# Three moves of small work between VectorE, GpSimd and ScalarE in a fused attention and expert kernel

## The diff under test

Three things are moved. (1) In chunk 0, `early_w1(1)` goes behind the second accumulation, and the sixth sum of unit 1 goes behind the first one. (2) Of unit 0's ten sums GpSimd does four between its norms and three right behind them; the last three go to VectorE, sum 7 behind the second weight tile's maximum, 8 and 9 behind the scale of the hidden values. (3) From tile 11 on ScalarE takes the high half of an earlier tile between a tile's squares and their logarithm.

```diff
@@ gpsimd
-                if t is not None and TILES - 6 <= t < TILES - 1:
+                if t is not None and TILES - 6 <= t < TILES - 2:
                     token_form(t - (TILES - 6))
-            for n in range(5, 8):
-                token_form(n)
-            pool.wait_ge(l_ready, TOPK)
-            for n in range(8, 10):
+            for n in range(4, 7):
                 token_form(n)
@@ scalar, variance_and_inverse
                     nc.scalar.activation(junk, xa[:, t, :], ACT.Square,
                                          bias=nm[:, t:t + 1], accum_out=ssq[:, t:t + 1]).then_inc(sq_done, 1)
+                if t is not None and t > TILES - 6:
+                    high(t - (LAG_HIGH - LAG_RESIDUAL))
                 if u is not None:
@@ scalar, the steps
-                if at(s, LAG_HIGH) is not None:
+                if at(s, LAG_HIGH) is not None and not (at(s, LAG_RESIDUAL) is not None
+                                                        and at(s, LAG_RESIDUAL) > TILES - 6):
                     high(at(s, LAG_HIGH))
@@ vector
-            def token_form(n):
-
-                wait(dve, xf2_ready, n - (n in (1, 4)))
-                out, plus, minus, op = form_sum(1, n)
-                nc.vector.tensor_tensor(out, plus, minus, op).then_inc(xf2_ready, 1)
+            def token_form(k, n):
+
+                done = (xf_ready, xf2_ready)[k]
+                wait(dve, done, n - (n in (1, 4)))
+                out, plus, minus, op = form_sum(k, n)
+                nc.vector.tensor_tensor(out, plus, minus, op).then_inc(done, 1)
@@ vector, start
                 for f in range(1, FT):
                     bound_tile(f)
+                    if f == 1:
+                        token_form(0, 7)
                     low_w1(0, 0, f - 1)
@@
                 scales(HID, HID + 1, 0, HID + 1).then_inc(de_ready, 1)
+                for n in range(8, 10):
+                    token_form(0, n)
                 dve.wait_ge(d_w2, 16)
@@ vector, plain
                 begin_down(0, 0, 0)
-                for n in range(6):
-                    token_form(n)
+                for n in range(5):
+                    token_form(1, n)
                 collect(0, 0, 0, 0)
+                token_form(1, 5)
                 up_low(0, 0, 1, 0)
+                collect(0, 0, 0, 1)
                 early_w1(1)
-                collect(0, 0, 0, 1)
                 up_low(0, 0, 1, 1)
@@
                 for n in range(6, 10):
-                    token_form(n)
+                    token_form(1, n)
```

## The program it belongs to

```python
    x = x + _wkv(time_decay, time_first, _layernorm(x), ctx)      # (8, 256, 512), a scan over 256 steps
    x = x + _ffn(_layernorm(x), gate_w, w1, b1, w2, b2)

    # _ffn, on 2048 tokens of width 512
    router_logits = x @ gate_w.T                                   # 8 experts
    _, sel = jax.lax.top_k(router_logits.sum(axis=0), 2)           # two experts for all tokens
    rw = jax.nn.softmax(router_logits[:, sel], axis=1)
    h = jax.nn.gelu(jnp.einsum('nd,kdf->knf', x, w1[sel]) + b1[sel][:, None, :])   # 2048 wide
    y = jnp.einsum('knf,kfd->knd', h, w2[sel]) + b2[sel][:, None, :]
    out = jnp.einsum('nk,knd->nd', rw, y)
```

## The kernel as it stood

| what | value |
|---|---|
| time, median of 3 | 762.71 us |
| the profiled execution, its own time | 761.74 us |
| its span in the profile | 760.0 us |
| TensorE busy | 700.2 us (92%) |
| VectorE busy | 499.5 us (66%) |
| ScalarE busy | 391.5 us (52%) |
| GpSimd busy | 98.0 us (13%) |
| chain that ended last, by engine | TensorE 81%, VectorE 9%, ScalarE 3%, issue 3%, GpSimd 1%, DMA 1% |

### One profiled run, no edit

How to read it: one execution, slowest core, us unless ns; L and a number is a source line. 1 busy time by engine, 2 the same in 40 slices (tenths; PEclk the granted TensorE clock), 3 DMA queues, 4 the chain that set the end, 5 groups by cost and what they waited for, 6 DMA issues and landing times.

```text
span 760.0 us, 9771 instructions
## 1 busy us (share of the span) xinstructions
PE 700.2 (92%) x3362; PEld 339.8 (45%) x3362; DVE 499.5 (66%) x837; ACT 391.5 (52%) x632; POOL 98.0 (13%) x112
## 2 busy tenths in 40 slices
PE   3466579989999999999999999999999999999998
PEld 2355454434444444444444444444444444444443
DVE  6999966997765665576556655665576556544443
ACT  5679866826546544644365445544454456334430
POOL 2455481201100200020001000010002000000000
PEclk9997669999999999999999999999999999999999
DMA  9300005201100300030002000110011000000112
GB/s 317 129 1 0 1 1 160 90 1 56 55 1 1 111 0 1 2 110 1 1 1 97 14 1 0 65 47 0 0 55 55 0 0 0 1 0 1 56 68 98
DMA packets 17108, 30.44 MB, mean 40 GB/s; under 512 B 800, under 2 KB 2984, under 8 KB 17072
## 3 DMA queue, kind: packets, MB, share of 16 engines
q1 hardware_dynamic: 16896, 29.89, 11.2%
q10 hardware_dynamic: 176, 0.09, 0.0%
HBM read 25.78 MB, written 4.19 MB: 39 GB/s over the span
## 4 chain that ended last, share of the span: by engine, by line
PE 81%; DVE 9%; ACT 3%; issue 3%; DMA 1%; POOL 1%; SPq 0%; DVEq 0%; ACTq 0%; POOLq 0%
PE ps L1552 14%; PE ps L1553 14%; PE ps L1554 14%; PE ps L1578 11%; PE ps L1580 11%; PE ps L1582 11%; DVE arena_t L912 2%; DMA xa<-in_x_dram 1%; DVE arena_t L922 1%; DVE ps L904 1%; PE ps L1493 1%; PE ps L1494 1%; PE ps L1495 1%; DVE arena_y L1110 1%; DVE bn L877 1%
## 5 line engine op out<-in xcount | busy, mean ns | idle before, releaser
L1552 PE MATMUL ps<-arena_y,arena_v 128*128 128x512 f16 x512 | 194.1, 379 | 2.7 <-DVE xa L1241 2.7
L1553 PE MATMUL ps<-arena_y,arena_v 128*128 128x512 f16 x512 | 194.0, 379 | 0.0
L1554 PE MATMUL ps<-arena_y,arena_v 128*128 128x512 f16 x512 | 194.0, 379 | 0.0
L1291 DVE SCALAR_TENSOR_TENSOR arena_v<-arena_t,scale,arena_v 128x512 f16<-128x512 f32 x112 | 86.5, 772 | 118.2 <-ACT arena_v L818 118.2
L1241 DVE SCALAR_TENSOR_TENSOR xa<-ps,rwd,xa 128x512 f32<-128x512 f32 x128 | 95.7, 748 | 66.7 <-PE ps L1554 66.1
L814 ACT ACTIVATE arena_t<-arena_t,bias,gsc 128x512 f32<-128x512 f32 x84 | 68.2, 812 | 100.6 <-DVE arena_t L1327 53.2
L818 ACT ACTIVATE arena_v<-arena_t,scale 128x512 f16<-128x512 f32 x112 | 81.1, 724 | 4.9
L1552 PEld LDWEIGHTS ps<-arena_y,arena_v 128*128 128x128 f16 x512 | 50.1, 98 | 63.9 <-DVE xa L1241 3.1
L1554 PEld LDWEIGHTS ps<-arena_y,arena_v 128*128 128x128 f16 x512 | 50.1, 98 | 60.4
L1553 PEld LDWEIGHTS ps<-arena_y,arena_v 128*128 128x128 f16 x512 | 50.1, 98 | 60.0
L581 POOL TENSOR_TENSOR arena_s<-stage 128x512 f32<-128x512 f32 x7 | 8.9, 1271 | 370.3 <-DMA stage<-in_L_ffn_w_dram 344.9
(11 more groups left out here) (218 smaller groups left out, 1129.8 us busy)
## 6 DMA issues: line engine op xcount, KB each, us to landing
stage<-in_L_ffn_w_dram SPq DMA_DIRECT2D x15, 1024.0 KB, 5.2
arena_v<-in_ctx_dram SPq DMA_DIRECT2D x4, 1024.0 KB, 14.0
out_dram<-xa SPq DMA_DIRECT2D x16, 256.0 KB, 2.0
xa<-in_x_dram SPq DMA_DIRECT2D x3, 1024.0 KB, 12.0
xa<-in_x_dram SPq DMA_DIRECT2D x4, 256.0 KB, 3.4
stage<-in_L_ffn_w_dram SPq DMA_DIRECT2D x4, 256.0 KB, 3.7
b2b<-in_L_ffn_b_dram SPq DMA_DIRECT2D x2, 256.0 KB, 7.0
b1rows<-in_L_ffn_b_dram ACTq DMA_DIRECT2D x1, 64.0 KB
```

The costliest lines, as they stand in the source:

```text
L1291: nc.vector.scalar_tensor_tensor(hl[:, n, f, :], g32[:, slot, :], scale[:, par, HID:HID + 1], hh[:, n, f, :], ALU.mult, ALU.subtract).then ...
L1552: nc.tensor.matmul(psB[t], hid_h, w2h[:, par, f, :], start=(f == 0), stop=False)
L1553: nc.tensor.matmul(psB[t], hid_h, w2l[:, par, f, :], start=False, stop=False)
L1554: last = nc.tensor.matmul(psB[t], hid_l, w2h[:, par, f, :], start=False, stop=(f == FT - 1))
```

## Forecast, written ahead of the run

The last norm behind GpSimd's token sum bounds the attention tail; TensorE, with one 2.66 us hole, bounds the expert part. Gains of 2.6 + 0.5 - 0.3 = 2.8 us make 759.9 us, range 759.0 to 761.2 us.

## Timing with the edit

Faster: a run takes 0.54% less time than it did.

After the change the kernel takes 758.15 us (median of 6 runs, 757.57 to 759.16), against 762.46 us before (6 runs, 761.69 to 762.71): 4.31 us less, a ratio of 0.9946 with a 95% interval of 0.9933 to 0.9958. The profiled executions took 758.23 us (span 756.4) and 761.74 us (span 760.0), so the two traces differ by 3.6 us. The profiled execution of the kernel before lies at the low end of its runs, and that turns out to matter.

A forecast was written before the change was run, and what follows sets the result against it.

The forecast's parts named there:

- the first term of the sum: First down product, chunk 0: TensorE's 2.66 us wait before tile 3 nearly all comes back, taken as 2.6 us.
- The tail: Last steps of the attention part: 0.4 us gained from the token sum taken out ahead of GpSimd's last norm.
- ScalarE's order: Tail of the attention part: perhaps 0.1 us gained from ScalarE's changed order, its work per step staying the same.
- The sums moved to VectorE: Expert part: sums 8 and 9 cost VectorE about 1.4 us; waits absorb part, leaving about 0.7 us of delay.
- The new stall: Before tile 3 of the second down product: TensorE likely stalls 0.2 to 0.5 us, as VectorE runs later.
- GpSimd's share in the routing: Routing: freed GpSimd contention is worth little, as ScalarE and TensorE's token forms set the end there.

## Afterwards

### Why the prediction was right in its direction and too small in its size

The forecast was 759.9 us in a range of 759.0 to 761.2 us; the kernel takes 758.15 us. The direction and the place were right, the gain of 4.31 us was forecast as 2.8 us (counted from 762.71 us, where the kernel before takes 762.46 us by six runs).

**The main cause** of the gain is TensorE's idle time in chunk 0, where tile 3 of the first down product waited for VectorE to accumulate tile 1 out of the PSUM bank that both use. On VectorE that accumulation stood behind the maximum over the next weight. With that order changed alone in the kernel before, the kernel took 758.83 us, 3.55 us less than the 762.38 us beside it. With that order alone undone in the kernel after, it took 763.04 us, no faster than the kernel before.

**The step that failed** is the first term of the sum: "nearly all of the 2.66 us comes back", taken as 2.6 us. The idle time did come back whole (2.8 us, from the matmul due at 154.32 to the one at 157.13), but it was not the hole's whole price. Behind the hole TensorE's granted clock can fall from 1.00 to 0.50, from 2.4 to 1.2 GHz. It did so in the trace with the order undone: after a hole of 2.67 us and three matmuls at full pace, eight matmuls came every 0.43 us instead of 0.22 us, 1.7 us lost. It did not in the trace of the kernel before, whose profiled execution (761.74 us) was among its quickest, so the forecast had no row that showed it. Ten matmuls that nobody reads, put into the hole, tell the two costs apart. With the order undone they removed the slow stretch in the trace and the kernel went from 763.04 to 761.06 us, though tile 3 began no earlier. The kernel before, with these matmuls and nothing else changed, took 0.81 us less (762.04 against 762.85 us). The order alone was worth 3.55 us, near the 2.8 + 0.81 = 3.6 us that hole and filling give, where the forecast had 2.6 us. That is the best account of the surplus, and not a full proof: the slow stretch stands in one of three traces with the hole open, the 0.81 us is known only to between 0.3 and 1.7 us, and the other 2.0 us (2.4 us, each beside the kernel before on its own chip) is more than the one stretch of 1.7 us. The Trainium skill's page "TensorE: Matmul & The Clock Gate", section "HAM oscillation — how this bites in real kernels", has this kind of loss behind long waits; the trace with 0.73 granted in the stretch agrees in kind, with three matmuls at full pace before the fall.

**The tail** was forecast at 0.4 us from the token sum taken out of GpSimd's way and 0.1 us from ScalarE's order. The last norm began 0.35 us earlier in relation to tile 9's norm, so this term was about right. ScalarE's order alone, in the kernel before, gave nothing (762.81 us, ratio 1.0010): there the norm still waited for GpSimd, with the inverse deviation ready 0.64 us ahead, and began 0.09 us earlier against tile 9's. The two traces show another 0.7 us up to the first scaled weight tile, all of it TensorE's clock: the last tile's turning took 0.66 us in place of 1.11 us, and the token forms reached the full clock one matmul earlier. That it belongs to the change is not shown: ScalarE's table load, which ends this stretch, began at 120.16, 120.08, 118.69 and 118.20 in the traces of four kernels with the old sums, and at 118.82, 119.12 and 119.25 in three with the new ones. With matmuls added to keep TensorE at work through the tail the clock stayed at 1.00 and ScalarE's table load came 2.1 us earlier, so the clock does set the pace there, though only about half of it reached the end, as TensorE then waited 1.33 us for the first weight's bound.

**The sums moved to VectorE** were forecast to delay it by 0.7 us, which nothing would wait for until later. TensorE did wait, at once: the second weight's bound came later, and TensorE's lead over the kernel before fell from 1.34 to 0.77 us there, a loss of 0.6 us. The forecast had looked at VectorE's own waits and missed this use by TensorE.

**The new stall** of 0.2 to 0.5 us forecast before tile 3 of the second down product did not come: TensorE has no wait for an accumulation in the trace after. VectorE passed its accumulation of tile 1 at 152.65, 0.9 us before it was needed, and stayed ahead. The forecast took 0.3 us off for this stall; the trace has the 0.6 us of the step above in its place.

**GpSimd's share in the routing** was forecast as worth little, and so it was. The two bias products on VectorE fell from 1.49 to 0.63 us once no sum ran on GpSimd beside them, but ScalarE reached its table load only at 118.82, behind the token forms. The Trainium skill's page "SBUF — State Buffer", section "Who interferes with whom", says that a VectorE instruction with two inputs in SBUF contends with a GpSimd instruction that reads SBUF; the two durations agree.

Together, by medians: 2.8 us for the hole, about 0.8 us for the slow stretches behind it, and 0.7 us for the rest of the change (758.83 us with the order alone against 758.15 us with all; with the hole filled in both, 762.04 against 761.06 us). This last part is not clear of the noise: the intervals overlap in both pairs, and with the hole left open the rest of the change took 0.66 us more than the kernel before, not less. The range was too narrow as well: single runs of the kernel before lay between 760.62 and 763.59 us on one chip, and the forecast took its two edges from one trace.

### What to carry to other kernels

A hole on TensorE of the size met here (2.7 us) is priced at its length plus what the clock may lose behind it: look at the pace of the matmuls after it in more than one execution, and at where the profiled execution stands among the timed runs. An accumulation that frees a PSUM bank goes ahead of bookkeeping for the next chunk, and a sum moved onto an engine is checked against every result that other engines take from it next, not only against that engine's own waits. To tell a hole's length from its effect on the clock, fill it with matmuls that nobody reads.

### What the runs showed of the hardware

- After a hole of 2.67 us TensorE ran three matmuls at full pace and only then fell to half the clock, for eight matmuls; in the traces of two other kernels a hole of 2.66 us left it at 1.00. What decides between the two is left open.
- The same order of work in the tail got the full clock back at different times in two executions: after twelve slow matmuls of 128x512 in the kernel before, after six in that kernel with its hole, which comes later, filled (first scaled weight tile at 121.45 and 119.98 us).
- With ten matmuls of 128x496 in the hole (2.26 us with the last one's end, 0.58 us idle after them) the clock stayed at 1.00 in both traces.
- Two added matmuls of 128x512 for each tile in the tail kept the granted clock at 1.00 from 104 to 118 us, where the kernel after had 0.50 from 112 to 116 us.
